# A second attention with products of its weights made on the chip, in a hybrid of four layers on one core

**Profiler page.** The page is one execution under the profiler, slowest core; times in us unless marked ns, Lnnn a source line. Parts: engine busy times, 40 slices in busy tenths (PEclk is TensorE's granted clock), DMA queues, the critical chain, the costliest instruction groups (busy, mean ns, idle before and its releaser), DMA issues.

```text
span 425.5 us, 5780 instructions
## 1 busy us (share of the span) xinstructions
PE 344.6 (81%) x1778; PEld 238.9 (56%) x1778; DVE 322.1 (76%) x517; ACT 246.8 (58%) x677; POOL 210.5 (49%) x235
## 2 busy tenths in 40 slices
PE   4858998786969998687888888798888879867674
PEld 3346755454648465465756666475665647555552
DVE  2764769786754361889999979979999799978463
ACT  2001568766542746678686767858677676852061
POOL 2984000000000002879789878959988887882000
PEclk9996969999996899899999899989999899895968
DMA  7900000000000110431604334050524505140000
GB/s 230 387 7 1 0 1 2 2 0 3 0 2 0 60 42 20 181 124 76 221 22 198 96 146 163 37 209 33 197 82 157 199 1 201 33 168 0 0 2 12
DMA packets 11345, 35.24 MB, mean 83 GB/s; under 512 B 2368, under 2 KB 2992, under 8 KB 11192
## 3 DMA queue, kind: packets, MB, share of 16 engines
q1 hardware_dynamic: 11032, 34.61, 22.7%
q10 hardware_dynamic: 288, 0.33, 0.3%
HBM read 34.54 MB, written 0.39 MB: 82 GB/s over the span
## 4 chain that ended last, share of the span: by engine, by line
PE 51%; DVE 29%; ACT 11%; issue 6%; POOL 1%; DMA 1%; DVEq 0%; SPq 0%
PE PS L655 16%; DVE big L1138 9%; ACT PS L1401 3%; DVE big L1126 3%; PE PS L634 3%; DVE big L1145 3%; PE PS L499 3%; PE PS L290 2%; PE PS L618 2%; PE PS L471 2%; DVE big L893 2%; DVE big L901 2%; ACT sg L1364 2%; PE PS L566 2%; PE PS L457 2%
## 5 line engine op out<-in xcount | busy, mean ns | idle before, releaser
L1138 DVE TENSOR_TENSOR_SCAN big<-PS,big 128x1024 f32<-128x1024 f32 x48 | 109.3, 2286 | 1.4 <-ACT PS L1401 1.1
L655 PE MATMUL PS<-big,cst 128*128 128x256 f32 x384 | 98.1, 414 | 0.0
L1401 ACT ACTIVATE PS<-dt,amat 128x255 f32<-128x255 f32 x192 | 79.7, 463 | 27.2 <-DVE dt L1110 21.6
L1607 POOL TENSOR_TENSOR big<-dtu,big 128x1024 f32<-128x1024 f32 x36 | 84.2, 2355 | 7.0 <-DVE dtu L1113 7.0
L655 PEld LDWEIGHTS PS<-big,cst 128*128 128x128 f32 x384 | 78.1, 209 | 15.4 <-issue 3.7
L1640 POOL TENSOR_SCALAR lnv<-mv 128x4 f32<-128x4 f32 x1 | 0.4, 419 | 110.5 <-DVE mv L761 110.5
L1145 DVE TENSOR_TENSOR big<-big,PS 128x1024 f32<-128x1024 f32 x36 | 43.8, 1218 | 0.9
L1244 ACT ACTIVATE big<-PS 128x512 f32<-128x512 f32 (+1 forms) x39 | 22.8, 586 | 28.9 <-PE PS L499 13.7
L634 PE MATMUL PS<-stack,pick_b 96*128 96x256 bf16 x144 | 22.8, 282 | 18.7 <-DVE big L1145 10.9
L1284 ACT ACTIVATE big<-PS,big 128x256 f32<-128x256 f32 x64 | 29.7, 472 | 10.0 <-DVE big L893 9.8
L1615 POOL TENSOR_TENSOR big<-big 128x1024 f32<-128x1024 f32 x12 | 28.3, 2358 | 2.8 <-DVE big L1138 2.8
(11 more groups left out here) (301 smaller groups left out, 635.8 us busy)
## 6 DMA issues: line engine op xcount, KB each, us to landing
big<-spill SPq DMA_DIRECT2D x48, 512.0 KB, 5.6
wmt<-in_wm SPq DMA_DIRECT2D x6, 418.0 KB, 3.2
w3t<-in_w SPq DMA_DIRECT2D x1, 1588.0 KB, 13.8
big<-routed SPq DMA_DIRECT2D x8, 128.0 KB, 2.9
w2t<-in_w SPq DMA_DIRECT2D x1, 896.0 KB, 10.5
cst<-in_const SPq DMA_DIRECT2D x1, 848.0 KB, 8.5
w5t<-in_w SPq DMA_DIRECT2D x1, 812.0 KB, 14.8
w1t<-in_w SPq DMA_DIRECT2D x1, 385.0 KB, 8.8
```

The lines of the kernel that those rows point to most:

```text
L655: last = pe.matmul(yps, ident, hc[:, g, s], start=False, stop=(g == NSG - 1 and s == SG - 1))
L1138: v.tensor_tensor_scan(flat(hst[g][:]), flat(da[g % 2]), flat(dbu[:, g]), 0.0, ALU.mult, ALU.add).then_inc(sem("m_h"), 1)
L1401: one = act.activation(da[g % 2][:, n, 1:N], dt[b][:, 1:N], ACT.Exp, scale=amat[k][:, col:col + 1])
L1607: pool.tensor_tensor(dbu[:, g], dtu[b][:].unsqueeze(1).to_broadcast([P, SG, N]), bsp[b][:, SG * (g - 1):SG * g], ALU.mult).then_inc(sem("m ...
```

**Old kernel.**

- median of three runs: 424.46 us (424.26 to 430.04)
- profiled execution, time: 427.26 us
- profiled execution, span: 425.5 us
- busy, share of the span: PE 81%, DVE 76%, ACT 58%, POOL 49%

**Computes.**

```python
def _L2_attn_ref(x, Wq, Wk, Wv, Wu, bu):
    b, t, k = x.shape                      # 2, 256, 64
    h = Wq.shape[1] // k                   # 8 heads
    scale = k ** (-0.25)
    q = (x @ Wq).reshape(b, t, h, k).transpose(0, 2, 1, 3) * scale
    kk = (x @ Wk).reshape(b, t, h, k).transpose(0, 2, 1, 3) * scale
    v = (x @ Wv).reshape(b, t, h, k).transpose(0, 2, 1, 3)
    dot = jnp.einsum('bhqk,bhsk->bhqs', q, kk)
    attn = jax.nn.softmax(dot, axis=-1)
    out = jnp.einsum('bhqs,bhsk->bhqk', attn, v)
    out = out.transpose(0, 2, 1, 3).reshape(b, t, h * k)
    return out @ Wu + bu
# t = t + _L2_attn_ref(_ln_t(t), ...)
```

**Change tried.**

- For each head the product Wq Wk^T (64 x 64, with the scale) and the product Wv Wu (64 x 64) are made on the chip. Transposes of Wq, Wk and Wv are issued behind the edge attention, the products behind the MLP of the first layer, with copies by ScalarE; in both places two spare matmuls remain of four.
- Scores of the second attention are (x Wq Wk^T) x^T: x is projected to one tensor (`qs`) per batch, and no keys. Values are x Wv Wu, and the outputs of the eight heads of a batch are summed in one bank of PSUM (`start` at the first pair, `stop` at the last). `wide_out` adds the upper and the lower 64 partitions with a constant (`fold`), once per batch.
- Queries are copied half by VectorE, half by ScalarE, and so are values. Projections go to banks 0 to 3 at heads 12 to 14 and 20 to 22.
- TensorE's loop goes by heads, and scores of pair p + 2 follow the transposes of pair p throughout; six more spare matmuls stand behind heads 1 to 3.
- `normalise` is two `tensor_scalar` over 256 columns each where it was one `tensor_tensor` over 512.
- Some increments of semaphores that nothing waits for go, and two pairs of semaphores are merged (left out below).

```diff
...
         probs = big[:, 0:1024].rearrange("p (s a m) -> p s a m", s=2, a=2)
+        SLOTS, NORMS = 2, 2
         slots = [big[:, at:at + 4 * 2 * N].rearrange("p (s a n) -> p s a n", s=4, a=2) for at in (3840, 17408)]
...
         qs = big[:, 20480:22528].rearrange("p (c b n) -> p c b n", c=4, b=B)
-        kT = big[:, 10240:12288].rearrange("p (c b n) -> p c b n", c=4, b=B)
+        wqk = big[:, 10240:10752].rearrange("p (c t d) -> p c t d", c=4, t=2)
+        wvu = big[:, 10752:11264].rearrange("p (c t d) -> p c t d", c=4, t=2)
+        wqT, wvT, wkT = (big[:, at:at + 256].rearrange("p (c d) -> p c d", c=4) for at in (11264, 11520, 11776))
         v2 = big[:, 12288:14336].rearrange("p (a b e) -> p a b e", a=2, b=B)
-        oT = big[:, 14336:16384].rearrange("p (c b n) -> p c b n", c=4, b=B)
+        oT = big[:, 14336:14848].rearrange("p (b n) -> p b n", b=B)
...
             return PS[:, at:at + 2, (c % 2) * N:(c % 2 + 1) * N]
-        def v_bank(b, a):
-            return 3 if a else 4 + b
...
             last.then_inc(sem("e_out"), 1)
-            spare(7, 4)
+            pe.wait_ge(sem("ld_w2"), 16)
+            for name, r, at in (("q", 0, PS[:, 0, 0:256]), ("k", 64, PS[:, 3, 0:256]), ("v", 0, PS[:, 0, 256:512])):
+                for c in range(4):
+                    last = pe.transpose(at[:, c * D:(c + 1) * D], W2.of(w2t, name)[r:r + 64, c * P:(c + 1) * P],
+                                        ident[r:r + 64, r:r + 64])
+            last.then_inc(sem("a_w"), 1)
+            spare(7, 2)
             to_T2(Y, PS[:, 2, 0:N], "ln_out", 1, "turned")
...
             last.then_inc(sem("f0_y"), 1)
-            spare(7, 4)
+            wu = W2.of(w2t, "u").rearrange("p (c e) -> p c e", c=4)
+            pe.wait_ge(sem("a_ws"), 2)
+            for at, left, right in ((0, wqT, wkT), (256, wvT, wu)):
+                for c in range(4):
+                    for r in range(2):
+                        for t in range(2):
+                            e = slice(64 * t, 64 * t + 64)
+                            last = pe.matmul(PS[64 * r:64 * r + 64, t, at + c * D:at + (c + 1) * D], left[e, c], right[e, c],
+                                             start=True, stop=True)
+            last.then_inc(sem("a_w"), 1)
+            spare(7, 2)
...
             pe.wait_ge(sem("ld_w1"), 16)
+            pe.wait_ge(sem("a_ws"), 4)
             for t, name in enumerate(("q", "qs", "k", "ks")):
...
             wo = W1.of(w1t, "o").rearrange("p (g c) -> p g c", g=2)
-            wu = W2.of(w2t, "u").rearrange("p (c e) -> p c e", c=4)
...
-                pe.wait_ge(sem("a_oT"), 4 * b + 4)
+                pe.wait_ge(sem("a_oT"), b + 1)
                 for a in range(HALF):
-                    for c in range(4):
-                        last = pe.matmul(PS[:, 5 * (1 - b), a * D:(a + 1) * D], oT[:, c, b, a * P:(a + 1) * P],
-                                         wu[:, c], start=(c == 0), stop=(c == 3))
+                    last = pe.matmul(PS[:, 4 + b, N + a * D:N + (a + 1) * D], oT[:, b, a * P:(a + 1) * P],
+                                     CONST.of(cst, "fold"), start=True, stop=True)
                 last.then_inc(sem("a_out"), 1)
...
-            def project_qk(b, half):
-                for c in range(2):
-                    for t, name in enumerate(("q", "k")):
-                        r = slice(64 * t, 64 * t + 64)
-                        last = pe.matmul(PS[:, 2 * half + t, c * N:(c + 1) * N],
-                                         W2.of(w2t, name)[r, (2 * half + c) * P:(2 * half + c + 1) * P], T2[b][r],
-                                         start=True, stop=True)
+            def project_q(b):
+                pe.wait_ge(sem("turned_sb"), 3 + b)
+                pe.wait_ge(sem("h_exp"), 4 * (4 * b + 7))
+                for c in range(4):
+                    r = slice(64 * (c % 2), 64 * (c % 2) + 64)
+                    last = pe.matmul(PS[:, c % 2, (c // 2) * N:(c // 2 + 1) * N], wqk[r, c].rearrange("p t d -> p (t d)"),
+                                     T2[b][r], start=True, stop=True)
                 last.then_inc(sem("a_proj"), 1)
...
+                pe.wait_ge(sem("h_exp"), 4 * (4 * b + 8))
                 for a in range(2):
                     r = slice(64 * a, 64 * a + 64)
-                    pe.matmul(PS[:, v_bank(b, a)], T2[b][r, a * P:(a + 1) * P], W2.of(w2t, "v")[r],
-                              start=True, stop=True).then_inc(sem("a_v"), 1)
+                    last = pe.matmul(PS[:, 2 + a], T2[b][r, a * P:(a + 1) * P], wvu[r].rearrange("p c t d -> p (c t d)"),
+                                     start=True, stop=True)
+                last.then_inc(sem("a_v"), 1)
...
                 b, c = divmod(p, 4)
-                if c < 2:
-                    pe.wait_ge(sem("a_q"), 2 * b + c + 1)
-                    pe.wait_ge(sem("a_k"), 2 * b + c + 1)
+                if c == 0:
+                    pe.wait_ge(sem("a_q"), b + 1)
+                    pe.wait_ge(sem("a_q2"), b + 1)
+                if c == 1:
+                    pe.wait_ge(sem("a_vs"), 2 * b + 2)
                 for a in range(2):
...
                         one = pe.matmul(PS[:, 2 * (p % 2) + t, a * N:(a + 1) * N], qs[r, c, b, a * P:(a + 1) * P],
-                                        kT[r, c, b], start=True, stop=True)
+                                        T2[b][r], start=True, stop=True)
                         if a == 1:
...
                 b, c = divmod(p, 4)
-                if c == 0:
-                    pe.wait_ge(sem("a_vs"), 2 * b + 2)
-                if p >= 1:
-                    pe.wait_ge(sem("a_oT"), p)
                 for m in range(2):
...
                         h = 2 * c + t
-                        last = pe.matmul(PS[64 * t:64 * t + 64, 4, (p % 2) * N:(p % 2 + 1) * N], v2[:, m, b, h * D:(h + 1) * D],
-                                         probsT(2 * (half + p) + t)[:, m], start=(m == 0), stop=(m == 1))
+                        last = pe.matmul(PS[64 * t:64 * t + 64, 4 + b, 0:N], v2[:, m, b, h * D:(h + 1) * D],
+                                         probsT(2 * (half + p) + t)[:, m], start=(c == 0 and m == 0), stop=(c == 3 and m == 1))
                 last.then_inc(sem("h_av"), 1)
...
             half = PAIRS // 2
-            scores = lambda p: r_scores(p) if p < half else a_scores(p - half)
-            for p in range(-1, PAIRS + 1):
-                joint, behind = {7: 0, 11: 1}.get(p), {8: 0, 12: 1}.get(p)
-                if joint is not None:
-                    turn(joint)
-                elif p + 1 < PAIRS and behind is None:
-                    if p >= 1:
-                        pe.wait_ge(sem("h_exp"), 4 * p)
-                    scores(p + 1)
-                    if p == 0:
-                        spare(4, 5)
-                if p in (5, 9):
-                    edge_out(p // 4 - 1)
-                if p == 13:
+            def scores(p):
+                if p >= 2:
+                    pe.wait_ge(sem("h_exp"), 4 * (p - 1))
+                if p < half:
+                    r_scores(p)
+                else:
+                    a_scores(p - half)
+            scores(0)
+            scores(1)
+            spare(4, 5)
+            for i in range(HEADS + 1):
+                p, t = divmod(i, 2)
+                if i < HEADS:
+                    pe.wait_ge(sem("h_norm"), NORMS * (i + 1))
+                    if i >= 2:
+                        pe.wait_ge(sem("h_pT"), i - 1)
+                    for a in range(2):
+                        for m in range(2):
+                            last = pe.transpose(PS[:, 6 + t, m * N + a * P:m * N + (a + 1) * P],
+                                                probs[:, i % SLOTS, a, m * P:(m + 1) * P], ident)
+                    last.then_inc(sem("h_t"), 1)
+                if 1 <= i <= 3:
+                    spare(4, 2)
+                if i in (9, 17):
+                    edge_out(i // 8 - 1)
+                if i in (11, 19):
+                    turn(i // 8 - 1)
+                if i in (12, 20):
+                    project_q(i // 8 - 1)
+                if i in (14, 22):
+                    project_v(i // 8 - 1)
+                if i == HEADS - 1:
                     wide_out(0)
-                for t in range(2):
-                    i = 2 * p + t
-                    if 0 <= p < PAIRS:
-                        pe.wait_ge(sem("h_norm"), i + 1)
-                        if i >= 2:
-                            pe.wait_ge(sem("h_pT"), i - 1)
-                        for a in range(2):
-                            for m in range(2):
-                                last = pe.transpose(PS[:, 6 + t, m * N + a * P:m * N + (a + 1) * P],
-                                                    probs[:, t, a, m * P:(m + 1) * P], ident)
-                        last.then_inc(sem("h_t"), 1)
-                    if t == 0 and joint is not None:
-                        pe.wait_ge(sem("ld_w2"), 16)
```

(173 more changed lines are left out.)

**Effect.** Faster: a run takes 3.0% less time than it did.

The changed kernel takes 410.99 us (median of four runs, 408.39 to 411.74), against 424.36 us for the kernel before (420.32 to 430.04); the ratio is 0.9704, 95% interval 0.9662 to 0.9746. Some executions of any version fall into a slower state, and ratios and intervals here leave those out: one of the kernel before (430.04 us) and two of the first experiment (423.62 and 425.62 us). The profiled executions took 411.74 us (span 409.9) and 427.26 us (span 425.5), so the two traces lie 15.6 us apart where the medians lie 13.4 apart.

The account below looks back on a forecast made before the run. The prediction took the attention stage to be bound by no engine alone, with hand-over waits in its second half. It summed 424.5 - 10 - 1.5 + 2.7, rounded to 415 us, range 408 to 422.

Parts of the forecast that it names:

- The second half of the pipeline: Heads 16 to 31: near the first half's pace, 15 x 0.57 = 8.5 us, plus 1.5 for VectorE, 10 us saved.
- the first half's pace: Heads of the first attention: 2.0 us a head, against 2.57 from the maximum of head 16 to that of 31.
- the 1.5 us for a lighter VectorE: Second half of the attention stage: VectorE's lighter load saves 1.5 us more, beyond the 8.5 us from pace.
- list of what VectorE loses: Taken from VectorE: the keys, two of four copies of values and six of eight copies of head outputs.
- where the count began: Gain of the second half counted from the maximum of head 16 to that of head 31, 38.6 us before.
- The products of weights: Ahead of the turn of X: 64 small passes take 4.5 us; with four spare passes the turn comes 2.7 us late.
- The first half: First attention's sixteen heads: split normalisation and six spare products put at 0 to 3 us, about 0.
- The split normalisation: Strongest way to not faster, in part: each adds 0.15 us, 5 us in 32 heads; slower by over 2%: 0.05.
- The end: Last output projection, 2.00 us on the path, shrinks to a quarter: 1.5 us saved.

Follow-up runs that it names:

- the first experiment: The changed kernel with the scores of the two new pairs one pair late at both joints, all work the same: median 419.96 us, 0.9804 of the kernel before.

**Why the prediction was nearly right, and too small in its sum.**

The forecast was 415 us, 9 us saved; measured were 410.99 us, 13.4 us saved in the median and 15.6 us in the spans of the two profiled executions. The forecast's own terms (424.5 - 10 - 1.5 + 2.7) give 415.7, which it rounded down.

**The main cause.** Before, the scores of the second attention's first pairs were issued late at each of the two points where a new batch enters (heads 16 and 24, the joints), because projections and copies of keys stood ahead of them. The chain of work that ended last shows it at head 16: projection of queries and keys, copy of the keys, scores, maxima (start and length in us):

```profile
78.75 1.09 PE PS L437 x8
...
79.87 0.70 DVE big L940
80.57 0.14 issue
80.70 1.16 PE PS L457 x8
81.86 1.27 DVE big L893 x2
```

The work of other heads did not fill these waits: TensorE was busy for 9.27 of 11.98 us there, VectorE for 9.20. The change projects the queries two to three heads earlier and issues the scores of a new batch in the same turn as all others. From the maximum of head 15 to that of head 19, and from head 23 to head 27, the time fell from 11.98 to 8.19 us and from 13.36 to 7.71 us, 9.44 us of the 15.6.

To see what order alone is worth, the scores were put late again in the changed kernel (the first pair by two heads, the second by one, with VectorE's normalisation of the old batch's last head ahead of the new maximum) and all work left as it is. The two stretches then took 13.03 and 12.11 us. At the second, where TensorE had its full clock, 4.40 of the 5.65 us came back. At the first 4.84 us came back, of which a lower clock has an estimated 1.35, worked out from the same transposes and scores at both points (3.10 us against 1.75); that leaves 3.5 of 3.79. So the order made most of the gain at these points, some 7.9 of 9.44 us. The waits of this run go through transposes and the projection of values, not through copies of keys: it shows what lateness alone costs, not the old chain again.

The other 1.25 us of the second point no run takes apart. The trace before has a candidate: the maximum of head 25 stood behind VectorE's copy of a pair's outputs, which waited for the product with the values,

```profile
103.41 1.04 PE PS L471 x8
...
104.47 0.42 DVE big L912
104.90 0.60 DVE big L893
```

and the changed kernel copies the outputs once per batch, at head 27. That the smaller projection (no keys, one bank per half) is what makes room for the earlier place is argued, not shown.

**The second half of the pipeline, forecast at 10 us:** from the maximum of head 16 to that of head 31 it took 38.55 us before and 28.49 after, 10.06 us less. The place was right, and so was the picture of hand-over waits that go: a head now takes 1.90 us there, which is the pace of the first half before. That the size came out to 0.1 us is partly luck. The forecast took the first half's pace as 2.0 us a head, from a stretch that reached 2.4 us past the maximum of head 15, into the first joint; between the maxima of heads 0 and 15 it was 1.91. The pace alone then gives 15 x 0.66, about 9.9 us, and the 1.5 us for a lighter VectorE on top would have overshot. Nor does that split hold: products of 5.3 us put back on VectorE cost 3.2 us in the last 16 heads. (The forecast's list of what VectorE loses also leaves out what it takes over, two copies of queries of 0.69 us each.) And 1.9 us of the gain lie in the last four heads, where the output projection of batch 0 no longer stands, now a quarter as long: put there again at its old length, it made them 1.91 us longer. The forecast gave this projection no term.

**The step that failed: where the count began.** The forecast counted from the maximum of head 16, and so left out the wait that ends in it. Head 15 to head 16 took 5.28 us before and 2.03 after, 3.25 us that belong to the first joint and were in no term.

**The products of weights, forecast at 2.7 us of delay,** were oversized: 64 passes were priced at 4.5 us, from passes of the whole array, and took 2.0. The transposes of X behind them came 0.35 us later and the first maximum 0.74 us. The passes followed each other every 31 ns at a granted clock of 0.50 (1.2 GHz), while the spare passes of the whole array right behind them, at the same clock, took 0.52 us each for four times the columns (2.07 us for four). The Trainium skill, "TensorEngine Tiling (Array Packing)", states under Key Properties that different tiles can load weights and multiply in parallel; the rate here agrees, though no run parts that from the shorter weight loads of 64 columns.

**The first half, forecast at no change,** gained 1.07 us up to head 15. Heads 0 to 10 took 18.92 us before, with the clock granted at 0.82, and 17.17 after, at 1.00; heads 10 to 15 took 0.68 us more, as the projections moved there (issued twice, they added 0.87 us to this stretch). The split normalisation, feared at up to 0.15 us more a head, saved 0.34 us in heads 0 to 10 and 0.8 in the whole pipeline, by the run with one product per head put back. Without the six spare matmuls the stretch of heads 0 to 10 took 15.75 us, at the full clock too, so they cost 1.4 us in that execution. Only one trace shows the kernel before; how much of its 18.92 us was the clock of that execution is open.

**The end, forecast at 1.5 us,** gave 1.8, in part by luck: from the maximum of head 31 to the copy of the next stage's turned input it took 14.16 us before and 12.37 after. The last projection took 0.66 us in place of 2.00, 1.34 less. Another 0.72 us came from 32 small passes of the next stage, which the change leaves alone: they took 4.55 us at a clock of 0.80 before and 3.83 at 0.95 after, and between 3.73 and 6.51 us in variants of the changed kernel, at clocks from 1.00 to 0.54. Ahead of the projection it took 0.26 us more than before.

Together: 10.06 + 3.25 + 1.79 + 1.07 - 0.74 = 15.4 us of the 15.6 between the two spans; behind this stage the two executions ran alike (290.95 us from there to the end of the span before, 290.78 after).

**What to carry to other kernels.**

In a software pipeline over several engines, look for the turns where one stage's issue falls a step behind: such a turn cost 3.5 (an estimate) and 4.4 us here with no work added. Begin to count at the last mark ahead of the wait, not at the mark that ends it, and take the pace that you compare with between the same marks. After such a mend ask which engine is busy throughout: here TensorE, busy for 15.70 of 15.83 us between heads 19 and 27, where a projection issued twice cost 0.87 of its 1.1 us. The engine beside it need not be free: products of 5.3 us added on VectorE cost 3.2 us.

**What the runs showed of the hardware that was not expected.**

Where the clock stayed at full speed, a stretch of fixed work took the same time to 0.01 us in executions of the changed kernel and of four variants that leave these heads alone (heads 0 to 10: 17.17, 17.17, 17.17, 17.16 and 17.17 us); where the granted clock fell to 0.74 over heads 10 to 15, the same work took 13.18 us and not 10.35. Comparing single stretches by marks therefore resolves a tenth of a microsecond where whole runs scatter by several.

The same wait of TensorE did not always have the same effect on its clock. Behind 2.70 us the granted clock fell to 0.74 at one joint and stayed at 1.00 at the other, in one execution; behind 0.96 us at the same place it fell in one execution and stayed in another.

A `tensor_scalar` of 128x256 in fp32 from SBUF to SBUF took 350 ns, a `tensor_tensor` or a copy from PSUM of that size 415 to 425 ns. The Trainium skill, "VectorE: DVE Perf Modes", in What auto-detection actually checks, states that the 2x two-port mode is taken if a single source and the destination are in SBUF, with outermost dimensions that are even or equal; the trace agrees in direction, and the gain here is about 70 ns.
